# The division's correcting step moved from VectorE to GpSimd in a bidirectional recurrence, and an earlier signal to TensorE

**Profiler page.** The page is one execution under the profiler, slowest core; times in us unless marked ns, Lnnn a source line. Parts: engine busy times, 40 slices in busy tenths (PEclk is TensorE's granted clock), DMA queues, the critical chain, the costliest instruction groups (busy, mean ns, idle before and its releaser), DMA issues.

```text
span 547.0 us, 6842 instructions
## 1 busy us (share of the span) xinstructions
PE 439.3 (80%) x2427; PEld 326.9 (60%) x2435; DVE 432.0 (79%) x849; ACT 229.9 (42%) x333; POOL 257.2 (47%) x258
## 2 busy tenths in 40 slices
PE   5899997577777777787748965989989989998943
PEld 5654445455555556666634834858677867676822
DVE  5777947989989989987648656879998989898753
ACT  0256653433333333322043234455645464645623
POOL 2232513855666665562402253446564656565141
PEclk9999998788788888878878977999998999999966
DMA  8600000000000000000030000000000000000000
GB/s 333 175 0 1 1 2 1 0 0 2 0 0 1 1 0 0 0 1 0 0 153 0 2 0 2 29 8 2 29 2 30 1 30 2 30 0 30 1 30 29
DMA packets 10609, 12.66 MB, mean 23 GB/s; under 512 B 720, under 2 KB 9296, under 8 KB 10576
## 3 DMA queue, kind: packets, MB, share of 16 engines
q1 hardware_dynamic: 9712, 9.77, 5.3%
q10 hardware_dynamic: 864, 2.47, 1.1%
HBM read 8.99 MB, written 3.24 MB: 22 GB/s over the span
## 4 chain that ended last, share of the span: by engine, by line
PE 52%; DVE 26%; issue 9%; ACT 5%; POOL 5%; DMA 1%; ACTq 0%; POOLq 0%; DVEq 0%
PE psum L1127 13%; PE psum L1191 11%; PE psum L1265 7%; PE psum L1182 6%; DVE arena L768 5%; PE psum L1183 5%; DVE arena L794 3%; DVE arena L849 2%; DVE z L590 2%; PE psum L1121 2%; DVE psum L703 2%; DVE k_all L706 1%; ACT z L1012 1%; ACT z L1010 1%; DVE z L704 1%
## 5 line engine op out<-in xcount | busy, mean ns | idle before, releaser
L1265 PE MATMUL psum<-vf_w,arena 128*128 128x192 f32 x396 | 72.8, 335 | 12.3 <-DVE arena L773 9.8
L1265 PEld LDWEIGHTS psum<-vf_w,arena 128*128 128x128 f32 x396 | 65.8, 194 | 15.7 <-DVE arena L773 11.1
L1182 PE MATMUL psum<-k_all,id 128*128 128x272 f32 (+1 forms) x96 | 42.9, 540 | 40.0 <-DVE k_all L706 36.1
L1191 PE MATMUL psum<-arena,id 128*128 128x272 f32 (+1 forms) x240 | 61.9, 408 | 9.0 <-POOL arena L431 5.6
L1191 PEld LDWEIGHTS psum<-arena,id 128*128 128x128 f32 x240 | 48.3, 202 | 18.9 <-DVE arena L698 9.7
L419 POOL TENSOR_TENSOR arena<-arena 128x1056 f32<-128x1056 f32 x12 | 23.4, 1946 | 67.6 <-DVE psum L663 67.6
L1182 PEld LDWEIGHTS psum<-k_all,id 128*128 128x128 f32 x96 | 24.9, 272 | 49.3 <-issue 44.0
L1049 ACT ACTIVATE arena<-psum,col,scale 128x512 f32<-128x512 f32 (+1 forms) x54 | 36.2, 745 | 37.8 <-PE psum L1294 37.2
L1038 ACT ACTIVATE arena<-psum,bias 128x512 f32<-128x512 f32 (+1 forms) x54 | 34.9, 651 | 32.8 <-PE psum L1127 32.8
L768 DVE TENSOR_TENSOR arena<-arena 128x512 f32<-128x512 f32 (+1 forms) x36 | 39.2, 1126 | 2.5 <-ACT arena L1038 2.5
L1003 ACT ACTIVATE psum<-psum 128x1056 f32<-128x1056 f32 x12 | 12.4, 1035 | 66.1 <-PE psum L1183 66.1
(11 more groups left out here) (176 smaller groups left out, 1081.3 us busy)
## 6 DMA issues: line engine op xcount, KB each, us to landing
hid<-txt SPq DMA_DIRECT2D x8, 384.0 KB, 3.7
out<-hid SPq DMA_DIRECT2D x8, 384.0 KB, 2.6
arena<-kf_src ACTq DMA_DIRECT2D x1, 768.0 KB, 7.1
arena<-w SPq DMA_DIRECT2D x1, 768.0 KB, 6.0
arena<-rows SPq DMA_DIRECT2D x1, 672.0 KB, 4.5
arena<-attn_w ACTq DMA_DIRECT2D x1, 576.0 KB, 4.7
vf_w<-vf_src ACTq DMA_DIRECT2D x1, 576.0 KB, 9.5
arena<-tok_w SPq DMA_DIRECT2D x1, 576.0 KB, 11.3
```

What stands on the lines that cost most here:

```text
L1182: pe.matmul(gain[par][:, cols], id32[:], slot(k_all, j)[:, at:at + n], start=True, stop=False)
L1191: mm = pe.matmul(gain[par][:, cols], id32[:], part, start=i == 0, stop=i == 2)
L1265: pe.matmul(ps[:, 0:C], kf[:, g, cols], vf_w[:, g], start=g == 0, stop=g == G - 1)
```

**Starting point.**

| | before |
|---|---|
| time, median of 3 (lowest to highest) | 547.63 us (546.3 to 548.46) |
| the profiled execution's own time, and its span | 548.77 us, 547.0 us |
| VectorE busy, whole span | 432.0 us (79%) |
| TensorE busy, whole span | 439.3 us (80%) |
| GpSimd busy, whole span | 257.2 us (47%) |
| recurrence, 115 to 278 us: VectorE / TensorE / GpSimd busy | 138.25 / 121.87 / 88.03 us of 163.00 |
| granted TensorE clock in that stretch | 0.85 |

**Reference program.**

```python
def _wkv_scan(w, k, v):
    def step(carry, kv):
        a, b, m = carry
        kt, vt = kv
        mm = jnp.maximum(m + w, kt)
        e1 = jnp.exp(m + w - mm)
        e2 = jnp.exp(kt - mm)
        return ((e1 * a + e2 * vt, e1 * b + e2, mm), (a, b, m))
...
def bi_wkv(w, u, k, v):
    ...
    M = jnp.maximum(jnp.maximum(mf, mb), kk)
    ef = jnp.exp(mf - M)
    eb = jnp.exp(mb - M)
    ec = jnp.exp(kk - M)
    y = (ef * af + eb * ab + ec * vt) / (ef * bf + eb * bb + ec)
...
x = x + sr * y @ Wo_a.T
```

**Change tried.** VectorE still makes the two products with the inverse, but writes them to two SBUF tiles of their own. The subtraction of 2 and the last product, one fused VectorE instruction before, become two GpSimd instructions, placed after GpSimd's other work of the following round. `y_ready` is now signalled by GpSimd. The waits that protect the PSUM buffers are on the two products: TensorE's first of four pieces of gain arguments waits for the product with the denominator, the second for the product with the numerator. ScalarE's next logarithm waits for `y_scaled` instead of `y_ready`. VectorE's products wait for the `y_ready` of the slot before.

```diff
--- before.py
+++ after.py
@@ -146,6 +146,7 @@
         decay = [carve(2 * T) for _ in range(2)]
         peak = [carve(T) for _ in range(2)]
         mix = [carve(3 * T) for _ in range(2)]
+        near_one, y_near = carve(T), carve(T)
         inverse, minus_id = (z[:].rearrange("p q n -> p (q n)")[:, a:a + n] for a, n in ((0, T), (T, P)))
         own_part = z16[:].rearrange("p a n -> p (a n)").bitcast(F32)[:, 0:T]
 
@@ -217,8 +218,8 @@
         decay_exp, gain_exp, mix_exp = sem("decay_exp"), sem("gain_exp"), sem("mix_exp")
         gain_v_ready, sums_b_ready, sums_a_ready = sem("gain_v_ready"), sem("sums_b_ready"), sem("sums_a_ready")
         edges_ready, den_parts, num_parts, own_num = (sem(n) for n in ("edges_ready", "den_parts", "num_parts", "own_num"))
-        den_summed, num_summed, den_log, inverse_ready, y_scaled, y_ready = (
-            sem(n) for n in ("den_summed", "num_summed", "den_log", "inverse_ready", "y_scaled", "y_ready"))
+        den_summed, num_summed, den_log, inverse_ready, den_scaled, y_scaled, minus_two, y_ready = (
+            sem(n) for n in ("den_summed", "num_summed", "den_log", "inverse_ready", "den_scaled", "y_scaled", "minus_two", "y_ready"))
         ry_ready, attn_done, x2_ready, hx_ready = (sem(n) for n in ("ry_ready", "attn_done", "x2_ready", "hx_ready"))
         z2_ready, z2_turned, hi2_ready, lo2_ready, z16b_ready = (
             sem(n) for n in ("z2_ready", "z2_turned", "hi2_ready", "lo2_ready", "z16b_ready"))
@@ -430,16 +431,26 @@
                 pool.wait_ge(sums_b_ready, j + 1)
                 nc.gpsimd.tensor_tensor(excl(sbk[par]), halves(mix[par])[:, 0:2], excl(sbk[par]), ALU.mult).then_inc(den_parts, 1)
 
+            def divide(j):
+                pool.wait_ge(den_scaled, j + 1)
+                pool.wait_ge(y_scaled, j + 1)
+                nc.gpsimd.tensor_scalar(near_one, near_one, 2.0, None, ALU.subtract).then_inc(minus_two, 1)
+                pool.wait_ge(minus_two, j + 1)
+                nc.gpsimd.tensor_tensor(slot(k_all, j), near_one, y_near, ALU.mult).then_inc(y_ready, 1)
+
             def wkv_round(j, par):
                 if j + 1 < SLOTS:
                     arguments(j + 1, 1 - par)
                 weighted(j, par)
                 own(j, par)
+                if j:
+                    divide(j - 1)
 
             pool.wait_ge(k_stored, 2 + B + PAIRS)
             pool.wait_ge(v_stored, 2 + B + PAIRS)
             arguments(0, 0)
             wkv_schedule(wkv_round)
+            divide(SLOTS - 1)
 
 
             def powers2(s):
@@ -700,10 +711,9 @@
             def finish(j, par):
 
                 dve.wait_ge(inverse_ready, j + 1)
-                V.tensor_tensor(den_sum[par], den_sum[par], inverse, ALU.mult)
-                V.tensor_tensor(inverse, num_sum[par], inverse, ALU.mult).then_inc(y_scaled, 1)
-                dve.wait_ge(y_scaled, j + 1)
-                V.scalar_tensor_tensor(slot(k_all, j), den_sum[par], 2.0, inverse, ALU.subtract, ALU.mult).then_inc(y_ready, 1)
+                at_least(dve, y_ready, j)
+                V.tensor_tensor(near_one, den_sum[par], inverse, ALU.mult).then_inc(den_scaled, 1)
+                V.tensor_tensor(y_near, num_sum[par], inverse, ALU.mult).then_inc(y_scaled, 1)
 
             def wkv_round(j, par):
 
@@ -1006,7 +1016,7 @@
 
                 act.wait_ge(den_summed, j + 1)
                 act.wait_ge(num_summed, j + 1)
-                at_least(act, y_ready, j)
+                at_least(act, y_scaled, j)
                 A.activation(inverse, den_sum[par], ACT.Ln).then_inc(den_log, 1)
                 act.wait_ge(den_log, j + 1)
                 A.activation(inverse, inverse, ACT.Exp, scale=-1.0).then_inc(inverse_ready, 1)
@@ -1175,8 +1185,10 @@
             def gain_arguments(j, par):
 
                 pe.wait_ge(env_ready, j + 1)
-                at_least(pe, y_ready, j - 1)
+                at_least(pe, den_scaled, j - 1)
                 for i, cols in enumerate(PIECES):
+                    if i == 1:
+                        at_least(pe, y_scaled, j - 1)
                     at = (cols.start - 1) % T
                     n = cols.stop - cols.start
                     pe.matmul(gain[par][:, cols], id32[:], slot(k_all, j)[:, at:at + n], start=True, stop=False)
```

**Forecast.** Two nearly tied loops, one through TensorE and VectorE's own work, were taken to bound rounds. Ten rounds at 1.3 us plus 0.7 in the last, less 1 to 2 at the end: 547.6 - 12.5 = 535.1 us, range 530.5 to 540.5.

**Effect.** New time over old: 0.9686, so faster.

The changed kernel takes 530.84 us (median of 4, 529.46 to 532.1) against 548.05 us for the kernel before (546.3 to 549.39): ratio 0.9686, interval 0.9654 to 0.9718, so 17.2 us faster. The profiled execution took 532.1 us, its span is 530.3 us against 547.0.

The account below looks back on a forecast made before the run.

Parts of the forecast that it names:

- the first mechanism: In the recurrence's loop through TensorE: earlier release of the gain arguments drops two VectorE steps, 1.34 us a round.
- the loss at the end: After the last slot: the final GpSimd subtraction and product, up to 2.6 us, replace 0.72; 1 to 2 us lost once.
- the loop loses the second and third VectorE step of the division, 1.34 us: TensorE loop: first gain piece released after the product with the denominator, saving 0.62 + 0.72 us.
- the second piece's wait is hidden: TensorE's gain arguments: the 0.62 us wait for the product with the numerator hides behind the first piece's 1.25 us.
- a round of 15.6 us becomes about 14.3, with a floor of 12.9 us for both loops: Recurrence rounds: lower-clock rounds drop from 15.6 to about 14.3 us; neither TensorE's nor VectorE's loop falls below about 12.9.
- GpSimd takes the two instructions without delaying a round: GpSimd in each round: a product of 1.32 us and a subtraction bounded by 1.32 fit into 5.39 us idle.
- The last round: Final round of the recurrence, without gain arguments: gains about 0.7 us, from VectorE alone.
- the layers behind: Layers after the recurrence: they stay as they are, with no change in time.
- The strongest way to the other side: GpSimd's new instructions take 3.0 us each, GpSimd sets rounds at 15.8, total about 551 us; chance of slower 0.03.

**Why the prediction was near, and which of its terms were off.**

The forecast was 535.1 us with a range of 530.5 to 540.5; the kernel took 530.84 us, 17.2 us less than before where 12.5 were forecast. That is 0.3 us inside the range's lower end, and two of the four executions (529.46 and 530.26 us) lie below it. The direction and the first mechanism held. The ten rounds were forecast to gain 13 us and gained 17.6, since a second mechanism, TensorE's clock, stood in the sum with nothing; the loss at the end was also larger than forecast, and that the two errors partly cancel is luck.

**The main cause of the outcome** is the shorter loop through TensorE, by the earlier release and by a faster clock behind it. Before, a round was 9.12 us of sums, logarithm, exponential, division and waits, plus 5.1 to 6.5 us of gain arguments (8 products on TensorE, two records each in the trace), which waited for all three VectorE steps of the division. Released by the first of them, the fixed part is 7.76 us: 1.36 us less a round, 13.6 us in ten rounds. The gain arguments themselves took 49.0 us in sum instead of 56.34, 7.3 us less, at a TensorE clock that fell less. Against this, three full-clock rounds could not follow to 7.76 + 3.65 = 11.4 us, since VectorE's own round is 12.53 us; that gives back 1.1 us each, 3.3 us. So 13.6 + 7.3 - 3.3 = 17.6 us, the difference of the ten rounds as measured (147.52 less 129.92).

**Right: the loop loses the second and third VectorE step of the division, 1.34 us.** Measured 1.36. With the early release alone, the correcting step back on VectorE, the kernel took 536.4 us, 11.6 us below before; with all gain arguments waiting for the second product it took 539.0 us and each round 13.70 us.

**Right: the second piece's wait is hidden.** In a round at the full clock, where it is tightest, TensorE's first piece ran from 128.79 to 129.79 us, and the second product was done at 129.26.

**Wrong: a round of 15.6 us becomes about 14.3, with a floor of 12.9 us for both loops.** The prediction took the gain arguments' duration as given and only subtracted. But it changes with TensorE's idle time. Before, that was 3.61 us ahead of each group, and in every round part of the 8 products ran at half the clock (granted clock 0.85 from 115 to 250 us, a mixture of the levels 1.2 and 2.4 GHz; 0.90 in the changed kernel). After, it is 2.26 us ahead of seven of the ten groups, three of these ran at the full clock in 3.65 us, and one group in all instead of three took 6.5 us or more. With all gain arguments waiting for the second product the idle time was 2.87 us, and no group ran wholly at the full clock. The Trainium skill, "TensorE: Matmul & The Clock Gate", section "HAM oscillation — how this bites in real kernels", describes a loop whose waits between bursts of products make each burst start at the lower clock. The trace agrees in part: before, six of the ten groups started at the lower clock (1.24 or 1.25 us for the first two records, against 0.70 at the full clock), the other four (0.80 to 0.85 us) fell to it within these two records, and VectorE and ScalarE, not a transfer, made the wait.

That idleness is the cause was tried directly: with six extra products a round in TensorE's gap of the kernel before, and the division with its late release as before, the granted clock was 1.00, the gain arguments took 3.64 us in every round and the kernel 530.46 us. The clock by itself was thus worth as much as the whole change, down to VectorE's floor of 13.24 us. In the ten rounds it gave less, 15.56 us against 17.60; the evenness comes from the rest, since this kernel does not pay the change's 2.33 us at the end and its last round is 11.59 us against 12.53. In the changed kernel, seven extra products a round gave 527.5 us.

The floor was mis-stated as well: 12.9 us is the loop through TensorE with the clock left as it was, while the same sentence of the prediction had VectorE's work at 12.5 us, and 12.53 us is where rounds stopped.

**Right: GpSimd takes the two instructions without delaying a round**, though with less room than the sum assumed: the subtraction took 1.53 us where 1.32 was the bound, GpSimd is busy 11.08 of 12.50 us, and at least 0.74 us of idle time is left ahead of its next work, where 5.39 us were read before.

**Too small: the loss at the end, "1 to 2 us".** From the first product of the last slot to the next layer's first product it is 4.45 us instead of 2.12: the subtraction (1.53) and product (1.30) on GpSimd and their hand-overs replace 0.72 us. It cost 2.33 us. The last round gained 0.74 us (0.7 forecast, for VectorE alone), though its chain also holds TensorE's sums of 7.3 us. The start lost 0.36 us and the layers behind, forecast to stay as they were, gained 1.05; neither was looked into, and executions of the same kernel differ by more (529.46 to 532.1 us).

The strongest way to the other side, GpSimd setting the round at some 15.8 us, did not come: its instructions lengthened nothing on VectorE, whose steps beside them kept 1.25, 1.23 and 0.72 us as in the kernel before.

Still open: why the clock falls and returns at a different point in each group of gain arguments, 5.04 to 5.33 us in six of ten and 6.60 in one after the same 3.37 us of idle time that elsewhere gave 5.04. The idle time just ahead is not the whole account: in the last round the sums stood behind 3.38 us of it both in the kernel before, where they took 7.29 us, and in the kernel before with extra products in the earlier rounds, where they took 5.61 us at a granted clock of 1.00.

**What to carry to other kernels.**

When a step taken out of a loop shortens an idle gap of TensorE, price the products behind the gap at both clock levels before summing. The trace of the kernel before already had both in one group (1.06 and 0.59 us for products of 256 columns), and between 3.65 and 6.5 us for the group lies more than the 1.3 us of the two steps. Look for a release that can come at the last read of a buffer instead of at the end of the computation, and then see which engine's own busy time is the next floor. Where TensorE idles in a tuned loop and its clock falls, a few extra products that nobody reads, short enough to delay nothing, tell in one run what the clock is worth.

**What the runs showed that was not expected.**

- A VectorE instruction with two SBUF operands took longer beside GpSimd in two cases. The fused step went from 0.71 to 1.24 us and GpSimd's product beside it from 1.30 to 1.76 us when both operands of the step lay in SBUF; the step that takes the maximum with the peaks went from 0.76 to 2.49 us beside GpSimd's 1.95 us subtraction when the peaks moved from PSUM to SBUF (GpSimd's own 1.95 us stayed), and the kernel from 548.07 to 557.07 us. The fused step of the last slot, from SBUF with GpSimd idle, took 0.71 us, so it is the two together that cost. The Trainium skill, "SBUF — State Buffer", section "Who interferes with whom", says that an instruction of VectorE with two SBUF inputs contends with one of GpSimd that reads SBUF, and one with at most one SBUF input, outside the modes that use two ports, does not; the traces agree on both, since the products of the changed kernel, with one operand in PSUM, kept 0.71 and 0.70 us.
- GpSimd's subtraction of a constant, one operand, took longer (1.53 us) than its product of two operands of the same size (1.30 us).
- An fp32 product of 232 columns cost TensorE 0.41 us at the full clock, as two records. Nine of them behind the sums and three behind the second product held up the division by 1.33 us and ate nearly the whole gain of the clock: 546.49 us, where five and one gave 530.46.
